# Softmax over graph segments taken against the running maximum, with sums that decay in the scan

### Which function is being tuned?

```python
h = relu(layernorm(x))
msg = relu(h[src] + edge_attr @ W_edge) + 1e-7
max_per = segment_max(msg, dst)
exp_s = exp(msg - max_per[dst])
sum_per = segment_sum(exp_s, dst)
alpha = exp_s / (sum_per[dst] + 1e-16)
agg = segment_sum(msg * alpha, dst)
hid = batchnorm((agg + h) @ W1)            # statistics over all nodes
x = x + relu(hid) @ W2
h2 = relu(layernorm(x))                    # second layer: mean over neighbours
neigh = segment_sum(h2[src], dst) / max(count, 1)
x = x + relu(concat(h2, neigh) @ W + b)
```

### What does the change do?

The backward scans of the maximum go away. Each edge's exponential is now taken against the running maximum as it stands at that edge, exp(a - m), with a subtraction on VectorE as before, but into `e_sum` and not over the maximum. To put earlier terms on the newer maximum, the scans multiply the running value by a decay exp(m[i-1] - m[i]) (f32) in place of the 8-bit flag. Its argument is made on TensorE in PSUM, from three products for each of two pieces of a chunk: -1 times the maximum, the row `begin` (0, or -1e30 where a segment begins) spread over the partitions by `half_sel` in bf16, and the maximum shifted by one column. ScalarE takes the exponential of it. The rows of `begin` are made once, put in DRAM, and loaded chunk by chunk. ScalarE's tables are loaded by hand, one set for both exponential and logarithm ahead of the softmax and one set behind it. The 50 pieces of zeros are issued five behind each of ten loads of `begin`, which wait for the softmax's progress, and not in one loop. The gram matrix of the node stage is copied out of its PSUM bank ahead of the softmax and added again at the end. New constants (`minus`, which is minus the identity, and `half_sel`) are made at the start.

```diff
--- before.py
+++ after.py
...
@@ -241,11 +249,12 @@
         ps_g = psum[:, 7, :]
         ps_mean, ps_rstd = ([psum[:, 4, (2 * s + n) * BT:(2 * s + n + 1) * BT] for s in range(2)] for n in range(2))
         ps_mean2, ps_rstd2 = ([psum[:, 0, (2 * s + n) * BT:(2 * s + n + 1) * BT] for s in range(2)] for n in range(2))
-        ps_link = psum[:, 4, 256:258]
+        ps_arg, ps_exp, ps_inv = (psum[:, n:n + 2, :].rearrange("p a b -> p (a b)")[:, 0:W] for n in (2, 4, 6))
+        ps_link = ps_arg[:, 0:2]
+        ps_link_max = psum[:, 7, 511:512]
+        arg_pieces = ((0, 4 * P), (4 * P, W))
         ps_msg = [ps_z, psum[:, 5:7, :]]
         ps_msg_flat = [m.rearrange("p a b -> p (a b)") for m in ps_msg]
-        ps_exp = ps_msg_flat[0][:, 0:W]
-        ps_inv = ps_msg_flat[1][:, 0:W]
 
 
         const_made, raw_filled, raw_in, idx_float, idx_step, idx_turned, idx_made = \
...
@@ -511,7 +526,10 @@
                 e.dma_start(beta_c, beta.rearrange("(p o) -> p o", o=1)).then_inc(weights_in, 16)
 
             def keep_flags():
-                e.wait_ge(flags_made, 3)
+                e.wait_ge(flags_made, 5)
+                for a in range(2):
+                    e.dma_start(begin_tab[a, 1:HALF + 1].rearrange("(t p) -> t p", p=P), begins[0:HT, a, :])\
+                        .then_inc(begin_put, 16)
                 for a in range(2):
                     e.dma_start(same_tab[a, 1:HALF + 1].rearrange("(t p) -> t p", p=P), goes_on8[0:HT, a, :])\
                         .then_inc(same_put, 16)
...
@@ -519,6 +537,11 @@
                 for a in range(2):
                     e.dma_start(same[a * D:(a + 1) * D, 1:HALF],
                                 same_tab[a:a + 1, 1:HALF].to_broadcast([D, HALF - 1])).then_inc(same_in, 16)
+
+            def load_begins(c):
+                first = 1 if c == 0 else 0
+                e.dma_start(begin[c % 4][0:2, first:W], begin_tab[:, c * W + first:(c + 1) * W])\
+                    .then_inc(begin_in[c % 4], 16)
 
             def attr(at, n):
                 return edge_attr[ds(at, n), :].rearrange("(j p) d -> p j d", p=P)
...
@@ -594,8 +620,12 @@
 
             for c in range(2):
                 load_dest(Chunk(DESTS, 2, 0, c))
-            with e.Fori(0, ZEROS) as i:
-                zero(i)
+            for c in range(4, EC):
+                e.wait_ge(decay_arg, c - 3)
+                load_begins(c)
+                for piece in range((c - 4) * 5, (c - 3) * 5):
+                    zero(piece)
+            assert ZEROS == 5 * (EC - 4)
             e.dma_start(bias_sb[:, :].rearrange("p (t d) -> p t d", d=D),
                         b_out.rearrange("(a t d) -> a t d", a=1, t=1).to_broadcast([P, 8, D])).then_inc(bias_in, 16)
             e.wait_ge(agg_made, EC)
...
@@ -759,28 +789,57 @@
             run(e, SOURCES, attr_step, lag=1, lead=1)
 
             e.wait_ge(run_made, EC)
-            e.matmul(ps_link[:, 0:1], swap[:, :], reg_m[:, BORDER], start=True, stop=True).then_inc(link_ps, 1)
+            e.wait_ge(gram_kept, 2)
+            e.matmul(ps_link_max, swap[:, :], reg_m[:, BORDER], start=True, stop=True).then_inc(link_ps, 1)
+
+            def max_ready(c):
+                if c == 0:
+                    e.wait_ge(msg_made, EC - 1)
+                if c == EC - 1:
+                    e.wait_ge(msg_made, EC)
+                    e.wait_ge(max_linked, 2)
+
+            def decay_args(c):
+
+                max_ready(c)
+                wait_past(e, decay_made, c)
+                e.wait_ge(begin_in[c % 4], (c // 4 + 1) * 16)
+                for a, b in arg_pieces:
+                    skip = 1 if c == 0 and a == 0 else 0
+                    m = c * W + a
+                    e.matmul(ps_arg[:, a:b], minus[:, :], reg_m[:, m:c * W + b],
+                             start=True, stop=False, skip_group_check=True)
+                    e.matmul(ps_arg[:, a:b], half_sel[0:2, :], begin[c % 4][0:2, a:b],
+                             start=False, stop=False, skip_group_check=True)
+                    mm = e.matmul(ps_arg[:, a + skip:b], ident[:, :], reg_m[:, m + skip - 1:c * W + b - 1],
+                                  start=False, stop=True, skip_group_check=True)
+                mm.then_inc(decay_arg, 1)
+
+            def turn_agg(c):
+                e.wait_ge(agg_made, c + 1)
+                wait_past(e, agg_rows, c)
+                for j in range(EJ):
+                    mm = e.transpose(ps_agg[:, j * P:(j + 1) * P], agg_t[c % 2][:, j * P:(j + 1) * P],
+                                     ident[:, :])
+                mm.then_inc(agg_turned, 1)
 
             def bring_sums():
 
-                e.wait_ge(max_linked, 1)
+                e.wait_ge(decay_made, EC)
                 e.wait_ge(e_summed, EC)
-                e.matmul(ps_link[:, 0:1], swap[:, :], reg_m[:, BORDER], start=True, stop=True).then_inc(link_ps, 1)
+                e.matmul(ps_link[:, 0:1], swap[:, :], e_sum[(EC - 1) % 2][:, W - 1:W], start=True, stop=True)\
+                    .then_inc(link_ps, 1)
                 e.wait_ge(a_summed, EC)
                 e.matmul(ps_link[:, 1:2], swap[:, :], reg_a[:, BORDER], start=True, stop=True).then_inc(link_ps, 1)
 
-            def turn_agg(at):
-                ch = at(0)
-                if at(2) is None and at(1):
+            decay_args(0)
+            for c in range(EC + 2):
+                if c + 1 < EC:
+                    decay_args(c + 1)
+                if c >= 2:
+                    turn_agg(c - 2)
+                if c == EC - 1:
                     bring_sums()
-                e.wait_ge(agg_made, ch.c + 1)
-                wait_past(e, agg_rows, ch.c)
-                for j in range(EJ):
-                    mm = e.transpose(ps_agg[:, j * P:(j + 1) * P], agg_t[ch.s][:, j * P:(j + 1) * P],
-                                     ident[:, :])
-                mm.then_inc(agg_turned, 1)
-
-            run(e, EDGES, turn_agg, lead=2)
 
 
             def turn_h(ch, u):
...
@@ -989,45 +1049,54 @@
             run(e, SOURCES, first_sources, lag=2)
 
 
-            def exponent(ch):
-                e.wait_ge(arg_made, ch.c + 1)
-                wait_past(e, a_summed, ch.c)
-                e.activation(ps_exp, reg_m[:, cols(ch)], ACT.Exp).then_inc(exp_made, 1)
-
-            def logarithm(ch, last):
-
-                e.wait_ge(e_summed, ch.c + 1)
-                if last:
+            def exponent(c):
+                e.wait_ge(exp_arg, c + 1)
+                wait_past(e, a_summed, c)
+                e.activation(ps_exp, e_sum[c % 2], ACT.Exp).then_inc(exp_made, 1)
+
+            def decays(c):
+                e.wait_ge(decay_arg, c + 1)
+                wait_past(e, a_summed, c - 1)
+                e.activation(decay[c % 2], ps_arg, ACT.Exp).then_inc(decay_made, 1)
+
+            def logarithm(c):
+
+                e.wait_ge(e_summed, c + 1)
+                if c == EC - 1:
                     e.wait_ge(sums_linked, 2)
-                e.activation(xc[ch.s][:, 0:W], reg_m[:, cols(ch)], ACT.Ln, bias=soft_eps).then_inc(inv_guess, 1)
-
-            def inverse(ch):
-
-                wait_past(e, agg_made, ch.c)
-                e.wait_ge(inv_guess, ch.c * 2 + 1)
-                e.activation(ps_inv, xc[ch.s][:, 0:W], ACT.Exp, scale=-1.0).then_inc(inv_guess, 1)
-
-            def end_rows(ch):
-
-                e.wait_ge(agg_turned, ch.c + 1)
+                e.activation(xc[c % 2][:, 0:W], e_sum[c % 2], ACT.Ln, bias=soft_eps).then_inc(inv_guess, 1)
+
+            def inverse(c):
+
+                wait_past(e, agg_made, c)
+                e.wait_ge(inv_guess, c * 2 + 1)
+                e.activation(ps_inv, xc[c % 2][:, 0:W], ACT.Exp, scale=-1.0).then_inc(inv_guess, 1)
+
+            def end_rows(c):
+
+                e.wait_ge(agg_turned, c + 1)
                 for t in range(ET):
-                    at = ch.c * ET + t
+                    at = c * ET + t
                     act = e.activation(reg_m[:, at * D:(at + 1) * D], ps_agg[:, t * D:(t + 1) * D], ACT.Copy,
                                        scale=seg_end[:, at:at + 1])
                 act.then_inc(agg_rows, 1)
 
-            def soften(at):
-                if at(-1):
-                    logarithm(at(-1), last=at(0) is None)
-                if at(0):
-                    exponent(at(0))
-                if at(-1):
-                    inverse(at(-1))
-                if at(-2):
-                    end_rows(at(-2))
-
+            e.preload_act_table_set("natural_log_exp_and_others")
             e.wait_ge(msg_made, EC)
-            run_flat(EDGES, soften, lag=2)
+            decays(0)
+            for c in range(EC + 2):
+                if c < EC:
+                    exponent(c)
+                if 1 <= c <= EC:
+                    logarithm(c - 1)
+                if c + 1 < EC:
+                    decays(c + 1)
+                if 1 <= c <= EC:
+                    inverse(c - 1)
+                if c >= 2:
+                    end_rows(c - 2)
+
```

(167 more changed lines are left out.)

11 lines of the change are left out of this document (7 added, 4 removed).

### What does the profiler show before the change?

The page is one execution under the profiler, slowest core; times in us unless marked ns, Lnnn a source line. Parts: engine busy times, 40 slices in busy tenths (PEclk is TensorE's granted clock), DMA queues, the critical chain, the costliest instruction groups (busy, mean ns, idle before and its releaser), DMA issues. The chain is left out here.

```text
span 1392.4 us, 23066 instructions
## 1 busy us (share of the span) xinstructions
PE 981.5 (70%) x6779; PEld 797.5 (57%) x6779; DVE 1144.0 (82%) x1292; ACT 858.9 (62%) x2161; POOL 992.3 (71%) x1052
## 2 busy tenths in 40 slices
PE   1766766677111223558999999999997888988871
PEld 1655656555001112446777777777775667777761
DVE  4999999688999997966888888888885688888870
ACT  2888888455068887745666666666664455555530
POOL 4777777677876777777777767777776077777775
PEclk9999999899555555668999999999998899999985
DMA  5888888997894114673656666677665455545420
GB/s 131 263 288 285 279 283 271 284 237 217 339 408 151 52 52 134 197 236 99 204 197 207 205 200 225 218 234 243 229 232 187 133 154 168 170 149 177 153 65 16
DMA packets 148047, 277.57 MB, mean 199 GB/s; under 512 B 51448, under 2 KB 81502, under 8 KB 147870
## 3 DMA queue, kind: packets, MB, share of 16 engines
q1 hardware_dynamic: 113278, 227.11, 48.3%
q0 software_dynamic: 34720, 49.90, 13.1%
HBM read 156.48 MB, written 121.97 MB: 200 GB/s over the span
## 5 line engine op out<-in xcount | busy, mean ns | idle before, releaser
L852 PEld LDWEIGHTS psum<-w_sb,yb 128*128 128x128 f32 x2352 | 279.5, 195 | 78.5 <-issue 70.2
L852 PE MATMUL psum<-w_sb,yb 128*128 128x64 f32 x2352 | 292.1, 278 | 18.7 <-DVE x1b L1467 15.6
L455 POOL DMA_INDIRECT out_dram<-reg_m,put_idx x196 | 195.3, 997 | 107.9 <-issue 94.3
L1067 ACT ACTIVATE yb<-psum,vecs 128x1024 f32<-128x1024 f32 (+1 forms) x154 | 179.2, 1164 | 117.2 <-PE psum L809 112.9
L412 POOL DMA_INDIRECT gb<-in_x_dram,dst_idx x196 | 200.4, 1022 | 69.2 <-issue 61.6
L438 POOL DMA_INDIRECT agg_tab<-reg_m,put_idx x196 | 196.7, 1003 | 62.4 <-issue 62.4
L412 POOL DMA_INDIRECT gb<-in_x_dram,src_idx x196 | 185.5, 946 | 74.0 <-issue 59.4
L412 POOL DMA_INDIRECT gb<-agg_tab,src_idx x196 | 185.7, 948 | 64.0 <-issue 59.4
L712 PE MATMUL psum<-hb 128*128 128x129 f32 x784 | 105.1, 289 | 81.4 <-DVE hb L1207 81.4
L881 PE MATMUL psum<-wa_blk,h1t 128*128 128x128 f32 x980 | 151.2, 286 | 0.2 <-ACT h1t L1074 0.2
L712 PEld LDWEIGHTS psum<-hb 128*128 128x128 f32 x784 | 95.8, 199 | 92.5 <-DVE hb L1207 80.4
(11 more groups left out here) (187 smaller groups left out, 2167.4 us busy)
## 6 DMA issues: line engine op xcount, KB each, us to landing
reg_a<-in_x_dram SPq DMA_DIRECT2D x98, 512.0 KB, 5.9
ht_node<-reg_m SPq DMA_DIRECT2D x49, 512.0 KB, 3.5
reg_a<-ht_node SPq DMA_DIRECT2D x49, 512.0 KB
agg_tab<-zeros SPq DMA_DIRECT2D x50, 500.0 KB, 8.9
out_dram<-reg_a SPq DMA_DIRECT2D x48, 512.0 KB, 3.0
xb<-x_src SPq DMA_DIRECT2D x28, 448.0 KB, 5.0
xb<-x_dst SPq DMA_DIRECT2D x28, 448.0 KB, 3.5
x_src<-gb POOLq DMA_DIRECT2D x14, 448.0 KB, 5.8
```

Of the source, the lines that this page charges most:

```text
L455: e.indirect_dma_start(out, bass.IndirectOffsetOnAxis(ap=put_idx[:, tile_cols(c, t)], axis=0), dest_x1[c % 4][:, t * D:(t + 1) * D], None, ...
L852: mm = e.matmul(w_bank(ch, u)[:, (2 * j + a) * D:(2 * j + a + 1) * D], yb[u][:, (a * 4 + j) * P:(a * 4 + j + 1) * P], w2_sb[:, :], start=T ...
L1067: e.activation(yb[u][:, :].rearrange("p (a q) -> p a q", a=2)[:, :, 0:n * P], ps_z[:, :, 0:n * P], ACT.Relu, bias=shift_c, scale=scale_c). ...
```

### What were the times without the change?

| | before |
|---|---|
| time, median of 3 | 1403.85 us (1398.94 to 1407.41) |
| profiled execution: its own time, its span | 1394.16 us, 1392.4 us |
| busy: VectorE, GpSimd, TensorE, ScalarE | 82%, 71%, 70%, 62% |
| 440 to 480 us (softmax), busy of 40 us: VectorE, ScalarE, TensorE | 38.52, 34.88, 7.01 us; granted TensorE clock 0.50 |
| 560 to 580 us (DESTS), busy of 20 us: VectorE, TensorE | 18.48, 11.96 us; granted clock 0.59 |
| 680 to 700 us (second pass over nodes), busy of 20 us: VectorE, TensorE | 17.18, 20.00 us; granted clock 1.00 |
| softmax, starts of three successive scans of the sum on VectorE | 444.90, 454.51, 464.30 us |
| table loads of ScalarE in the softmax, lines 995 and 1002 | 1283 ns each, one for each of the two functions in each chunk |
| last row of x_dst written by GpSimd's queue, first scatter into agg_tab | 555.7 us, 556.6 us |

### Did it help?

Faster: a run takes 1.5% less time than it did.

| | before | changed |
|---|---|---|
| time, first comparison, median | 1405.63 us (4 executions) | 1385.26 us (1378.02 to 1389.17, 4 executions) |
| ratio to before | | 0.9845, 95% interval 0.9809 to 0.9881 |
| time, second comparison, median | 1407.21 us (11 executions) | 1385.67 us (6 executions) |
| ratio to before | | 0.9872, 95% interval 0.9832 to 0.9911 |
| profiled execution: time, span | 1394.16 us, 1392.4 us | 1378.02 us, 1376.3 us |

A forecast was written before the change was run, and what follows sets the result against it. The prediction took VectorE to set the pace where the change acts: a first sum scan 26 us earlier, less 3 us for exponentials and 1 us for copies, gives 22 us and 1382 us, range 1371 to 1398 us.

The forecast's parts named there:

- The start-up in place of the scans: Ahead of the softmax: decay arguments, two exponentials and two hand-overs take 7 us from 356 us; first sum scan 26 us earlier.
- The steady chunk: Softmax: VectorE keeps seven instructions a chunk; the exponential between subtraction and scan costs 0.2 us a chunk, 3 us.
- copies: Copies of the gram matrix and the flags, said to cost about 1 us.
- as was assumed: Softmax on VectorE: the scan was taken to cost the same with f32 decays.
- ScalarE's tables: Softmax on ScalarE: two table loads are traded for one exponential, leaving room; no gain in time was counted.
- TensorE's load: Softmax on TensorE: about 4.5 us of products a chunk beside seven transposes of 429 ns or less.
- the strongest way to slower: TensorE stays at 1.2 GHz, the decay loop reaches 12 us a chunk, giving back over 30 us, about 1412 us; little chance.
- The gain on its way to the end: After the softmax: the gain reaches the end undiminished if nothing else binds.
- the 22 us forecast: Whole kernel: 26 us from the earlier first sum scan, less 3 us for exponentials and 1 us for copies.
- GpSimd's slack ahead of the patches: GpSimd idles from 1077.47 to 1114.35 us, so it can start its patches some 36 us earlier at most.

### Why was the prediction right, and where its steps were off?

**The main cause.** The kernel is about 20 us faster because VectorE no longer runs 14 backward scans of the maximum, 29.6 us in which TensorE and ScalarE had nothing to do either, ahead of the softmax. With these scans put back into the changed kernel, and all else left changed, it took 1405.78 us against 1404.99 us for the kernel before (ratio 1.0, interval 0.9967 to 1.0033): the whole gain is theirs, to within 5 us. With the scans alone taken out of the kernel before, which leaves a part of the computation out, it took 1380.12 us, 24.9 us less; the changed kernel's median lay 20.4 and 21.5 us below the kernel before in two comparisons. The prediction, 1382 us in a range of 1371 to 1398 us, held for the measured 1385.26 us.

**The start-up in place of the scans: right, and its spread was not foreseen.** The prediction put the first scan of a sum at 363 us in place of 389.23 us, 26 us earlier; that is 9.9 us behind the last forward scan. In two traces of the changed kernel it came 8.84 us behind that scan (at 360.42 us) and 12.04 us behind it (at 365.45 us). The difference is TensorE's clock. At a granted clock of 1.00 a pair of records of 512 columns took 1.10 us and all arguments of the first chunk 4.2 us; in the other trace, at 0.66 from 355 to 365 us, they took 2.06 and 7.4 us. The products of the first chunk stand alone on the path there, so all 3.2 us are paid. Single microseconds of that stretch show 0.50 from 357 to 362 us and 1.00 from 363 us on, so that 0.66 is a mean over two levels. The Trainium skill, "TensorE: Matmul & The Clock Gate", section "What's actually happening", gives 1.2 and 2.4 GHz as the two states of this clock; the trace agrees.

**The steady chunk: one term was wrong.** The prediction charged 0.2 us a chunk, 3 us in all, for an exponential that has just one instruction of VectorE between the subtraction it needs and the scan that needs it, and 1 us for copies. The scans of the changed kernel follow each other every 9.67 us (416.03, 425.70, 435.37 us); before it was 9.61 and 9.79 us in turn, 9.70 us in the mean. From the first scan of a sum to the last chunk of the destinations it took 229.0 and 228.6 us in the changed kernel and 228.6 us before. Nothing was paid. One chunk's turn in the changed kernel, VectorE and then ScalarE:

```profile
413.89 1.09 DVE L1368 TENSOR_TENSOR hin<-reg_a,reg_m 128x896 f32<-128x896 f32 x1
414.90 1.08 DVE L1395 SCALAR_TENSOR_TENSOR yb<-psum,reg_a 128x896 f32<-128x896 f32 x1
416.03 2.08 DVE L1351 TENSOR_TENSOR_SCAN hin<-x1b,hin,psum 128x896 f32<-128x896 f32 x1
```

```profile
415.02 0.92 ACT L1055 ACTIVATE psum<-hin 128x896 f32<-128x896 f32 x1 [3.28 <-DVE hin L1368]
```

The subtraction (413.89 us) is over when ScalarE starts (415.02 us), the exponential of 0.92 us is over at 415.94 us, and the instruction on VectorE in between (414.90 us, 1.08 us) ends at 415.98 us. So the exponential is covered with 0.04 us to spare, and the scan starts at 416.03 us. The scan itself costs 2.08 us with f32 decays and 2.07 to 2.08 us with 8-bit flags, as was assumed.

**ScalarE's tables: dismissed a little too quickly.** The prediction said that two table loads less give ScalarE room and priced them at nothing. With one table set alone put into the kernel before, the part up to the end of the destinations' stage was 3.1 us shorter in the trace; the times, 1401.51 us against 1404.99 us (ratio 0.9965, interval 0.9929 to 1.0), agree but are hardly clear of noise. The steady chunk does not feel the loads, but the first two do: VectorE waited 1.27 and 1.34 us for an exponential with a load ahead of it. In the changed kernel little of this is left. From its first to its second scan of a sum it took 7.24 us, against 7.53 us before and 6.26 us with one table set alone. The 28 loads of 1.28 us that stood in the softmax from 387 us on are gone, and one stands ahead of it (354.62 us). The Trainium skill, "ScalarE: Activation LUTs", section "Table sets: the hidden batching unit", says that natural_log_exp_and_others holds both functions, so that one load serves both; the traces agree. The Trainium skill, "ScalarE: Activation LUTs", section "What ACT_TABLE_LOAD costs", gives a drain of about 1380 ns beside the load of about 1283 ns. The 1283 ns agree; no such drain shows here, where the exponential started 0.02 us after the load's end (386.98 + 1.28 = 388.26 us, start 388.28 us), and the measurement decides.

**TensorE's load: sized rightly, and the strongest way to slower did not come.** The prediction counted 3.9 us a chunk for the two f32 products, and feared that at 1.2 GHz they would double and the loop from decays to the next arguments would reach 12 us a chunk. At full clock the two products took 4.0 us, at the mixed clock 4.98 us in the mean. The granted clock was 0.78 in the middle of the softmax, up from 0.50; TensorE was busy 24.85 of 40 us there in place of 7.01 us. The lower level did come, in every second chunk or so. TensorE from 406 us, seven transposes and the first product of one chunk, and then the same product in the next chunk:

```profile
406.36 1.75 PE L822 MATMUL psum<-ident,yb 128*128 128x128 f32 x7 [3.71 <-DVE yb L1395]
408.08 2.08 PE L810 MATMUL psum<-reg_m,minus 128*128 128x512 f32 x2
...
417.76 1.13 PE L810 MATMUL psum<-reg_m,minus 128*128 128x512 f32 x2 [0.73 <-ACT x1b L1060]
```

The slow chunk kept TensorE busy from 406.36 to 415.45 us, 9.1 us, and the next scan of a sum still came 9.67 us behind the last one. The fast one began its products only at 417.76 us, when ScalarE let go of the arguments' buffer. So a single turn almost wholly at 1.2 GHz fits under the period, with about 0.6 us to spare. The prediction's case needs such turns in a row. Neither of the two traces of the changed kernel has two of them side by side, so what they would cost stays open.

**The gain on its way to the end: the step that was too simple.** The prediction let it arrive undiminished. Up to the last chunk of the destinations the change saved 26.9 us in one trace and 24.0 us in the other (before 264.7 us from the last forward scan; changed 237.8 and 240.7 us), more than the 22 us forecast; the medians show 20.4 and 21.5 us. That the forecast of 22 us came out so close to them is partly luck, as two misses offset each other: some 4 us too much was charged in the softmax, and nothing for what does not show at the end. GpSimd was not in the way. VectorE's longest wait for the rows of x by destination was 4.30 us before and 4.35 and 3.77 us after, and 29.80 us of GpSimd's slack ahead of the patches were left. What varies there is TensorE's clock where a stage starts. In the profiled execution of the kernel before, the second pass over the nodes began at 2.4 GHz (sixteen products in 2.00 us), in the changed kernel at 1.2 GHz (3.67 us), and the node pass took 422.6 and 427.7 us. It isn't the change that does this: in the kernel before with moved zeros alone the pass took 427.7 us as well, and with one table set alone 426.2 us. Products added to keep TensorE busier made the pass start at full clock, take 422.9 us and end 6.0 us earlier. The next stage then began at a granted clock of 0.50 against 0.83, and both profiled executions ended within 0.5 us; but a trace without the added products had 0.52 there too, and the medians differed by 3.9 us with intervals that overlap. So it is shown that the clock at the start of the node pass is worth about 5 us there. Over 25 executions of the kernel before the time went with the granted clock (0.854 to 0.876, correlation -0.93, about 8 us for 0.01).

The 3 to 6 us between the stage's gain and the medians' are not explained. The profiled execution of the kernel before was a lucky one, so its trace cannot tell what the rest of the program takes at the median: that part varied by 15 us between traces, whatever the kernel. And the gap is hardly clear of the noise: the interval of the first comparison reaches 26.8 us, that of the second 24 us.

### What carries over to other kernels?

A pass in which one engine works alone between two stages is worth nearly its full length when it goes (28.4 of 29.6 us up to the last chunk of the destinations, with nothing in its place), while table loads on an engine beside this pipelined loop were worth only the 3 us or so that they cost in its first turns; look at the waits of the first two chunks, not at busy shares. To replace such a pass, put the new work on the engines that were idle, and check for each hand-over whether an independent instruction of the pacing engine covers it: one of 1.08 us covered an exponential of 0.92 us with 0.04 us to spare. Compare a gain stage by stage over several traces before explaining what is missing at the end, because a single profiled execution of the kernel before can lie over 10 us off its median; its granted clock, beside those of the other executions, tells on which side.

### What did the runs show of the hardware?

The prefix scan of VectorE over 896 columns takes 2.08 us whether its first operand is 8-bit flags or f32 decays. A table load on ScalarE took 1.28 us and the next activation started 0.02 us behind it. The same pair of TensorE records of 512 columns took 1.10 us in one execution and 2.06 us in another of the same program, at granted clocks of 1.00 and 0.66 of the stretch around them; keeping the engine busier in one stage (13.13 in place of 12.25 us of 20) went with 0.82 in place of 0.59, and the next stage then started at full clock. One chunk of the softmax ran its products of 512 columns in 2.08 us and the next one in 1.13 us, within 10 us of the same execution. Over 25 executions of one kernel the mean granted clock spread from 0.854 to 0.876 and the time from 1411.41 to 1392.6 us with it.
